# Transposing the keys behind the transposed heads instead of between outer products and scores

## The chip, the cores and the metric

One core of one Trainium2 chip. The metric is device time of one execution in microseconds (us); smaller is better. The engines are TensorE (PE; its weight loads are listed apart as PEld), VectorE (DVE), ScalarE (ACT), GpSimd (POOL) and SyncE (SP, which only starts transfers here).

## What is computed

Eight sequences of 1024 tokens with 128 features. A layer norm gives `xn`; the result is `x` plus a causal linear attention of 16 heads (64 wide) plus a mixture of 8 experts with the two best chosen per token. The attention is:

```
q = q / max|q|,  k = k / max|k|                  # over the sequence, per head
kv   = cumsum(k[..., :, None] * v[..., None, :]) # running sum of outer products
num  = cumsum(v) + einsum('bhnd,bhnde->bhne', q, kv)
den  = arange(1, n+1) + einsum('bhnd,bhnd->bhn', q, cumsum(k))
x = x + (num / den[..., None]) @ Wo.T + bo + moe(xn)
```

## The kernel before

The attention runs in 64 steps `g`, one per chunk of 128 tokens; `b = g // 8` is the sequence and `c = g % 8` the chunk in it. While step `g` is worked on, the projections for the next sequence (`fill`, `norms`, `logits`) are spread over the steps of this one. After the 64 steps comes the expert part, a hardware loop over tiles of 256 sorted tokens.

Every engine has its program written out by hand, in order; the engines meet only by semaphores. On PE one step with `c` from 0 to 5 runs, in this order: `heads_from(g)` (the old state times the queries, L1401 and L1409, and the masked scores times the values, L1420), `values(g+2)`, sometimes `transpose_x`, `project(g-1)` (L1457), `outer(g+1)` (keys times values, 64 products, L1435), `keys(g+2)` (16 transposes of the keys, L1369), `scores(g+2)` (64 products, L1383; 128 where `c` is 0), `norms` (L1322), four `fill`s (L1283 to L1285), and `turn(g)` (16 transposes of the finished heads, L1446). With `c` = 6 there are no scores; `c` = 7 has a branch of its own with another order.

The 64-wide products use a quarter of the PE array each (shape 64*64 in the rows), the two kinds of transposes a half (64*128), `norms` 128*32, projections and fills the whole (128*128).

`keys(g)` writes two PSUM banks; ACT's `keys_out(g)` (L659) copies them to `kn`, of which there is one copy, and `outer(g)` reads it. `turn(g)` writes two banks; ACT's `heads_out(g)` (L670) copies them to `numT`, which `project(g)` reads. The eight PSUM banks are given out in turn: `psum_order` lists every use of a bank in PE's order, use number n takes bank n mod 8, and `wait_bank` lets it wait until use n - 8 has been copied out. So a moved use changes which copy each of its neighbours waits for.

DVE copies fills, masks the scores (L928), divides the heads (L936 to L945) and adds the outer products to the state (L963). POOL scatters normalised tokens, sorted by expert, to memory (L519), and in the last sequence the padding too (L570); the expert part begins when these have landed.

Of the kernel before, what the change touches and what calls it, by code (L numbers as in the profile page):

```python
# [10 lines left out]
C = B * N // P  # L11
# [25 lines left out]
def build(nc, x, wkq, wv, wo, bo, rw, gate_up_w, down_head, down_tail, out):  # L37
# [9 lines left out]
    with ctx:  # L47
# [194 lines left out]
        def uses_x(G):  # L242
            return [("x", G)]
# [10 lines left out]
        def uses_KT(g):  # L254
            return [("KT", g, 0), ("KT", g, 1)]
# [13 lines left out]
        def uses_T(g):  # L269
            return [("T", g, 0), ("T", g, 1)]  # L270

        def psum_order():

            for j in range(2):
                yield from uses_x(j)
            for j in range(NCP):
                yield from uses_fills(j, 0)
                yield from uses_logits(j)
                if j < 2:
                    yield from uses_x(j + 2)  # L280
                if j == 3:
                    yield ("VC", 0)
                if j > 0:
                    yield from uses_norm(j - 1, 1)
                yield from uses_fills(j, 1)
                yield from uses_norm(j, 0)
            yield from uses_V(0)
            yield from uses_norm(3, 1)
            yield from uses_V(1)
            yield from uses_KT(0)  # L290
            yield ("C", 0)
            yield from uses_S(0)
            yield from uses_D(0)
            yield from uses_KT(1)
            for g in range(C):
                b, c = g // CB, g % CB
                G, more = NCP * (b + 1) + c // 2, b < B - 1
                if c == 0 and g > 0:
                    yield ("O", g - 1)
                yield from uses_N(g)  # L300
                if c == CB - 1 and more:
                    yield from uses_norm(G, 0)
                    yield from uses_fills(G, 1)
                    yield from uses_V(g + 2)
                    yield from uses_norm(G, 1)
                    yield ("O", g - 1)
                    yield from uses_T(g)
                    yield ("C", b + 1)
                    yield from uses_D(g + 1)
                    yield from uses_KT(g + 2)  # L310
                    yield from uses_S(g + 1)
                    continue
                if g + 2 < C:
                    yield from uses_V(g + 2)
                if c in (0, 2, 4, 5) and more:
                    yield from uses_x(G + (c == 5))
                if c == 6 and more:
                    yield ("VC", b + 1)
                if c > 0:
                    yield ("O", g - 1)  # L320
                if g + 1 < C:
                    yield from uses_D(g + 1)
                if g + 2 < C:
                    yield from uses_KT(g + 2)
                if c == 0:
                    yield from uses_S(g + 1)
                if c < CB - 2:
                    yield from uses_S(g + 2)
                if c == rank_at(b):
                    yield ("R", b)  # L330
                if more:
                    if c > 0:
                        yield from uses_norm(G - 1 + c % 2, 1 - c % 2)
                    yield from uses_fills(G, c % 2)
                    if c % 2 == 0:
                        yield from uses_logits(G)
                yield from uses_T(g)
            yield ("tile",)
            yield ("O", C - 1)

# [286 lines left out]
        def _(act):  # L627
# [28 lines left out]
            def keys_out(g):  # L656
                act.wait_ge(a_KT, g + 1)
                for par in range(2):
                    act.activation(kn[:, par].rearrange("p h e -> p (h e)"), pbank("KT", g, par)[:], ACT.Copy).then_inc(e_kn, 1)  # L659
# [7 lines left out]
            def heads_out(g):  # L667
                act.wait_ge(a_T, g + 1)
                for t in range(2):
                    act.activation(numT[:, :, halves(t)], pbank("T", g, t)[:].rearrange("p (h i) -> p h i", i=DH),  # L670
                                   ACT.Copy).then_inc(e_nT, 1)
# [52 lines left out]
            for g in range(C):  # L724
                b, c = g // CB, g % CB
                G, more = NCP * (b + 1) + c // 2, b < B - 1
                if c > 0:
                    heads_out(g - 1)
                if c == CB - 1 and more:
                    if b < B - 2:  # L730
                        normalise(CB * (b + 2))
                        normalise(CB * (b + 2) + 1)
                    for f in range(4, 8):
                        square(G, f)
                    values_out(g + 2)
                    scale_root(b + 1)
                    heads_out(g)
                    scale_q(b + 1, 0)
                    keys_out(g + 2)
                    scale_q(b + 1, 1)  # L740
                    scale_q(b + 1, 2)
                    continue
                if g + 2 < C:
                    values_out(g + 2)
                if c in (0, 2, 4, 5) and more:
                    x_hi(G + (c == 5))
                if c == rank_at(b):
                    act.wait_ge(s_mm, b + 1)
                    act.activation(mm[:], mm[:], ACT.Exp).then_inc(s_exp, 1)
                if g + 2 < C:  # L750
                    keys_out(g + 2)
                if c + 3 < CB:
                    scale_q(b, c + 3)
                if c == 5 and b < B - 2:
                    batch_root(b + 2)
                if c == 5 and b == B - 2:
                    act.preload_act_table(ACT.Sqrt)
                if c in (1, 3, 4) and more:
                    n = c + 1 if c < 4 else c + 2
                    normalise(CB * (b + 1) + n)  # L760
                    normalise(CB * (b + 1) + n + 1)
                if more:
                    for f in range(4):
                        square(G, 4 * (c % 2) + f)
                if b == B - 1 and c in (5, 6):
                    if c == 5:
                        act.wait_ge(a_N, 2 * (g - 1) + 2)
                        act.wait_ge(f_te, 1)
                    for e in range(4 * (c - 5), 4 * (c - 5) + 4):
                        act.wait_ge(f_w[e], 16)  # L770
                        act.activation(guh[:, e], gu[:, e], ACT.Copy).then_inc(f_wh, 1)
# [505 lines left out]
        def _(pe):  # L1277
# [207 lines left out]
            for g in range(C):  # L1485
                b, c = g // CB, g % CB
                G, more = NCP * (b + 1) + c // 2, b < B - 1
                if c == 0 and g > 0:
                    project(g - 1)
                heads_from(g)  # L1490
                if c == CB - 1 and more:
                    norms(G, 0)
                    for f in range(4, 8):
                        fill(G, f)
                    values(g + 2)
                    norms(G, 1)
                    project(g - 1)
                    turn(g)
                    spread(b + 1)
                    outer(g + 1)  # L1500
                    keys(g + 2)
                    scores(g + 1)
                    continue
                if g + 2 < C:
                    values(g + 2)
                if c in (0, 2, 4, 5) and more:
                    transpose_x(G + (c == 5))
                if c == 6 and more:
                    sums(b + 1)
                if c > 0:  # L1510
                    project(g - 1)
                if g + 1 < C:
                    outer(g + 1)
                if g + 2 < C:
                    keys(g + 2)
                if c == 0:
                    scores(g + 1)
                if c < CB - 2:
                    scores(g + 2)
                if c == rank_at(b):  # L1520
                    rank(b)
                if more:
                    if c > 0:
                        norms(G - 1 + c % 2, 1 - c % 2)
                    for f in range(4):
                        fill(G, 4 * (c % 2) + f)
                    if c % 2 == 0:
                        logits(G)
                turn(g)
            wait_bank(pe, "tile")  # L1530
            pe.wait_ge(f_xt[0], 16)
            for h in range(2):
# [106 lines left out]
```

## Time and profile before

| | |
|---|---|
| median of 3 runs | 1239.43 us (1237.39 to 1242.34) |
| span of the profiled execution | 1242.8 us |
| PE, DVE, ACT, POOL busy | 93%, 72%, 58%, 26% |
| steps with c of 0 to 5, in sequences 1 to 6 | about 12 to 15 us each |
| attention, from the first step to the last scatter | about 62 to 936 us |

In the rows a time is in us from the start of the span. A row of the timeline gives the start of the first instruction of a group, the time that the group covers, engine, line, operation, output<-inputs, tile of the array, shape and count; ends of matmuls are modelled, so a group's length is read from its start to the start of the next. "issue" is time in which PE waited for nothing that the profile shows.

### The profile page before, as it was taken

To read this page: it belongs to the slowest core of one execution; us is meant where nothing else is said; L and a number is where in the kernel's file an instruction comes from. 1 tells how busy PE (TensorE), PEld (TensorE's weight loads), DVE (VectorE), ACT (ScalarE), POOL (GpSimd) and SP (SyncE) were. 2 spreads that over 40 slices of the span, in tenths; PEclk is the share of its full clock that TensorE was granted. 3 is DMA by queue.
4 is the path that set the end of the run, shared out by engine and by line. 5 is a ranking of instruction groups with operands and counts; after the bars stand their busy time and mean duration, and the time that the engine had idled before them with its cause. 6 is when DMAs were issued, how large, how long until landed. Compare 5 with 4: busy or idle time off the path is not lost.

```text
span 1242.8 us, 58424 instructions
## 1 busy us (share of the span) xinstructions
PE 1160.1 (93%) x24428; PEld 1034.6 (83%) x24429; DVE 898.1 (72%) x2511; ACT 716.8 (58%) x1700; POOL 322.8 (26%) x459
## 2 busy tenths in 40 slices
PE   6899999999999999999999999999997999999990
PEld 5688888878887888788888878887887999999990
DVE  6888778877887787788878878877883444444445
ACT  5576566646765665656466656656553555555550
POOL 4000111111111111111111111132472555545551
PEclk9999999999999999999999999999997999999995
DMA  7000000000000000000000000001235777777788
GB/s 245 1 4 6 12 12 12 14 12 12 15 12 12 12 17 12 12 12 13 14 12 15 12 12 15 14 21 54 61 105 184 263 266 272 261 270 265 261 299 338
DMA packets 58759, 107.56 MB, mean 87 GB/s; under 512 B 8944, under 2 KB 29552, under 8 KB 58544
## 3 DMA queue, kind: packets, MB, share of 16 engines
q1 hardware_dynamic: 48096, 81.09, 18.9%
q0 software_dynamic: 9152, 19.06, 4.7%
q8 instruction: 178, 2.92, 1.0%
q10 hardware_dynamic: 1296, 4.19, 0.8%
q14 instruction: 37, 0.30, 0.1%
HBM read 28.67 MB, written 24.45 MB: 43 GB/s over the span
## 4 chain that ended last, share of the span: by engine, by line
PE 81%; DVE 10%; issue 3%; POOL 2%; DMA 2%; ACT 1%; SPq 0%; DVEq 0%; POOLq 0%; ACTq 0%
PE bank L1283 12%; PE bank L1285 10%; PE bank L1284 10%; PE bank L1457 8%; PE bank L1569 7%; PE bank L1383 6%; PE bank L1435 5%; PE bank L1322 4%; PE bank L1420 4%; PE bank L1409 4%; PE bank L1369 3%; PE bank L1446 2%; DVE qs L871 2%; PE bank L1401 2%; POOL sorted_tokens L570 1%
## 5 line engine op out<-in xcount | busy, mean ns | idle before, releaser
L515 POOL COPY xn<-meta 128x2 f32<-128x2 f32 x128 | 26.7, 209 | 657.5 <-PE bank L1420 292.8
L1240 DVE TENSOR_TENSOR aT<-bank,aT 128x256 f32<-128x256 f32 (+1 forms) x213 | 90.2, 423 | 146.0 <-ACT aT L786 140.9
L615 POOL DMA_INDIRECT expert_rows<-yt,wdi x142 | 137.3, 967 | 142.5 <-ACT yt L792 120.3
L659 ACT ACTIVATE kn<-bank 128x512 f32<-128x512 f32 x128 | 69.5, 595 | 145.5 <-PE bank L1369 145.5
L1283 PE MATMUL bank<-xTh,Wh 128*128 128x256 f32 x512 | 152.5, 298 | 0.6 <-DVE xs L865 0.6
L677 ACT ACTIVATE qs<-qs,cvec 128x128 f32<-128x128 f32 x480 | 146.1, 394 | 0.2 <-DVE cvec L920 0.2
L1284 PE MATMUL bank<-xTh,Wl 128*128 128x256 f32 x512 | 145.7, 285 | 0.0
L1285 PE MATMUL bank<-xTl,Wh 128*128 128x256 f32 x512 | 145.6, 284 | 0.0
L1283 PEld LDWEIGHTS bank<-xTh,Wh 128*128 128x128 f32 x512 | 98.6, 193 | 47.8 <-issue 44.7
L519 POOL DMA_INDIRECT sorted_tokens<-xn,slot x128 | 124.8, 975 | 52.1 <-POOL xn L515 49.8
L1283 PE MATMUL bank<-xtTh,cw 128*128 128x256 f32 (+1 forms) x426 | 132.3, 311 | 2.1 <-issue 1.8
L1457 PEld LDWEIGHTS bank<-WoT,numT 128*128 128x128 f32 x1024 | 122.4, 194 | 14.1 <-issue 11.9
L664 ACT ACTIVATE vaug<-bank 128x512 f32<-128x512 f32 x128 | 75.3, 596 | 99.2 <-PE bank L1285 94.1
L1457 PE MATMUL bank<-WoT,numT 128*128 128x128 f32 x1024 | 128.8, 279 | 0.2 <-ACT numT L670 0.2
L1285 PE MATMUL bank<-xtTl,cw 128*128 128x256 f32 (+1 forms) x426 | 121.0, 284 | 0.0
L1284 PE MATMUL bank<-xtTh,cw 128*128 128x256 f32 (+1 forms) x426 | 120.7, 283 | 0.0
L945 DVE TENSOR_TENSOR num<-bank,rden 64x256 f32<-64x256 f32 x256 | 108.0, 422 | 8.0
L786 ACT ACTIVATE aT<-bank 128x256 f32<-128x256 f32 (+1 forms) x213 | 81.6, 383 | 52.8 <-PE bank L1285 50.8
L1569 PE MATMUL bank<-dn,aT 128*128 (+1 forms) x864 | 108.9, 276 | 0.9 <-ACT yt L792 0.9
L653 ACT ACTIVATE sq<-qs 128x512 f32<-128x512 f32 x128 | 77.5, 629 | 52.6 <-DVE qs L871 43.7
L928 DVE SCALAR_TENSOR_TENSOR A<-bank,causal 128x512 f32<-128x512 f32 x128 | 81.8, 686 | 35.1 <-PE bank L1383 35.1
L1569 PEld LDWEIGHTS bank<-dn,aT 128*128 128x128 f32 (+1 forms) x864 | 103.3, 192 | 1.2 <-issue 1.1
(216 smaller groups left out, 2683.7 us busy)
## 6 DMA issues: line engine op xcount, KB each, us to landing
cw<-guh SPq DMA_DIRECT2D x71, 352.0 KB
cw<-gul SPq DMA_DIRECT2D x71, 352.0 KB
xt<-sorted_tokens SPq DMA_DIRECT2D x71, 132.0 KB, 2.2
er<-expert_rows SPq DMA_DIRECT2D x15, 512.0 KB, 7.0
xa<-in_x SPq DMA_DIRECT2D x8, 512.0 KB, 10.4
out<-xa ACTq DMA_DIRECT2D x7, 512.0 KB, 5.8
gu<-in_gate_up_w SPq DMA_DIRECT2D x8, 352.0 KB, 3.4
expert_rows<-yt,wdi POOLq DMA_INDIRECT x142, 2.3
```

The costliest lines, as they stand in the source:

```text
L519: pool.indirect_dma_start(xs_d, bass.IndirectOffsetOnAxis(ap=slot[:, g % XR, k:k + 1], axis=0), xn[:, g % XR, :], None).then_inc(c_out[k][ ...
L615: pool.indirect_dma_start(ys_d, bass.IndirectOffsetOnAxis(ap=wdi[:, q:q + 1], axis=0), yt[:, q, :], None).then_inc(f_sc[q], 16)
L677: last = act.activation(q_, q_, ACT.Copy, scale=cvec[:, p:p + 1])
L786: act.activation(aT[0:k, s, t, :], bank[1 + FT * s + t][0:k, 0:W], ACT.Silu).then_inc(f_sl, 1)
L928: dve.scalar_tensor_tensor(A[:, g % 2, par], pbank("S", g, par)[:].rearrange("p (h i) -> p h i", i=DH), 1.0, causal[:].unsqueeze(1).broadc ...
L945: last = dve.tensor_tensor(num[halves(t), 4 * hg:4 * hg + 4, 1, :], v[halves(1 - t), :, 0:DH], rden[halves(1 - t), hg, 1].unsqueeze(2).bro ...
L1240: last = dve.tensor_tensor(a_, bank[1 + FT * s + t][0:k, W:2 * W], a_, ALU.mult)
L1283: pe.matmul(dst, ah, bh, start=start, stop=False)
L1284: pe.matmul(dst, al, bh, start=False, stop=False)
L1285: return pe.matmul(dst, ah, bl, start=False, stop=stop)
L1457: last = pe.matmul(pbank("O", g)[:, 0:D], numT[:, p, :], WoT[:, p, :], start=(p == 0), stop=(p == HP - 1))
L1569: last = pe.matmul(bank[7][:, P * h:P * h + P], aT[0:k, s, t, P * h:P * h + P], dn[0:k, t, bass.ds(ex, 1), :].rearrange("p a f -> p (a f)" ...
```

## The change

The 16 transposes of the keys of chunk `g + 2` move from behind `outer(g+1)` to the end of the step, directly behind `turn(g)`. On ACT their copy moves from the middle of step `g` to the start of step `g + 1`, behind `heads_out`. The list of bank uses follows. Steps with `c` = 7 of the first seven sequences keep their order. No instruction is added or removed.

```diff
@@ psum_order
                 if g + 1 < C:
                     yield from uses_D(g + 1)
-                if g + 2 < C:
-                    yield from uses_KT(g + 2)
...
                 yield from uses_T(g)
+                if g + 2 < C:
+                    yield from uses_KT(g + 2)
@@ ScalarE
                 if c > 0:
                     heads_out(g - 1)
+                    if g + 1 < C:
+                        keys_out(g + 1)
...
-                if g + 2 < C:
-                    keys_out(g + 2)
                 if c + 3 < CB:
                     scale_q(b, c + 3)
@@ TensorE
                 if g + 1 < C:
                     outer(g + 1)
-                if g + 2 < C:
-                    keys(g + 2)
                 if c == 0:
                     scores(g + 1)
...
                 turn(g)
+                if g + 2 < C:
+                    keys(g + 2)
```

## Rows read from the trace of the kernel before

**Rows 1.** The page: PE's busy time (section 1) and the instruction queue (section 3).
```profile
PE 1160.1 (93%) x24428; PEld 1034.6 (83%) x24429; DVE 898.1 (72%) x2511; ACT 716.8 (58%) x1700; POOL 322.8 (26%) x459
...
q8 instruction: 178, 2.92, 1.0%
```

**Rows 2.** Waits of PE, 70 to 857 us: who, total us, times, longest.
```profile
PE bank L1322 <- ACT sq L653: 8.0, 7, 1.3
PE bank L1420 <- issue: 8.0, 8, 1.4
...
PE bank L1383 <- issue: 2.4, 4, 1.0
```

**Rows 3.** Timeline of PE, from one step (g = 25) into the next.
```profile
424.56 0.71 PE L1369 MATMUL bank<-ident,ks 64*128 64x64 f32 x16
...
426.36 1.07 PE L1322 MATMUL bank<-sq,nsel 128*32 128x512 f32 x8
...
430.42 0.71 PE L1446 MATMUL bank<-ident,num 64*128 64x64 f32 x16
431.06 0.30 PE L1401 MATMUL bank<-VC,sel 64*64 64x260 bf16 x4
```

**Rows 4.** The same step in windows some ns wide: instructions at the joins.
```profile
424.40 0.23 PE L1435 MATMUL bank<-vaug,kn 64*64 64x65 f32 x4
...
424.67 0.41 PE L1369 MATMUL bank<-ident,ks 64*128 64x64 f32 x8
...
425.05 0.23 PE L1369 MATMUL bank<-ident,ks 64*128 64x64 f32 x2
...
425.31 0.41 PE L1383 MATMUL bank<-qs,ks 64*64 64x64 f32 x15
...
430.90 0.23 PE L1446 MATMUL bank<-ident,num 64*128 64x64 f32 x2
...
431.60 0.23 PE L1409 MATMUL bank<-st,qs 64*64 64x65 f32 x4
431.66 0.28 PE L1401 MATMUL bank<-VC,sel 64*64 64x260 bf16 x4
```

**Rows 5.** Timeline of PE in a step with c = 6 (no scores).
```profile
493.24 0.71 PE L1369 MATMUL bank<-ident,ks 64*128 64x64 f32 x16
493.89 1.06 PE L1322 MATMUL bank<-sq,nsel 128*32 128x512 f32 x8
```

**Rows 6.** Timelines of ACT, PE and DVE: copies behind the turned heads; c = 7.
```profile
431.79 1.07 ACT L670 ACTIVATE numT<-bank 128x512 f32<-128x512 f32 x2
434.27 1.29 ACT L664 ACTIVATE vaug<-bank 128x512 f32<-128x512 f32 x2 [1.41 <-PE bank L1285]
...
505.35 2.42 ACT L653 ACTIVATE sq<-qs 128x512 f32<-128x512 f32 x4 [4.20 <-DVE qs L871]
...
433.27 0.50 PE L1283 MATMUL bank<-Wvh,xTh 128*128 128x512 f32 x1
...
436.86 0.85 PE L1435 MATMUL bank<-vaug,kn 64*64 64x65 f32 x41
...
428.37 2.85 DVE L871 COPY qs<-bank 128x512 f32<-128x512 f32 x4
```

**Rows 7.** Waits of POOL, 857 to 945 us, and DVE's timeline there.
```profile
POOL blank L547 <- DVE meta L1041: 21.4, 1, 21.4
...
POOL sorted_tokens L519 <- PE bank L1420: 0.5, 1, 0.5
...
864.58 2.48 DVE L928 SCALAR_TENSOR_TENSOR A<-bank,causal 128x512 f32<-128x512 f32 x4 [0.50 <-PE bank L1383]
...
877.64 1.29 DVE L928 SCALAR_TENSOR_TENSOR A<-bank,causal 128x512 f32<-128x512 f32 x2 [0.26 <-PE bank L1383]
```

**Rows 8.** Six and a half steps: stretch, length, busy time (instructions) of each engine, PEclk.
```profile
416.20:498.90 82.70, 81.35 (x2032) 70.17 (x2028) 67.94 (x192) 49.53 (x107) 13.87 (x24) 1.00 0.05 14
```

## The prediction

> **What bounds the kernel now.** I read the page first, then PE's waits, then PE's timeline of one step, then that of ACT, DVE and POOL around the moved work. The page has PE busy 93% of the span [rows 1]; the stretch of six and a half steps has it busy 81.35 of 82.70 us at the full granted clock [rows 8]. PE's waits from the second step to the last sequence are few: ACT's squares once per sequence (8.0 us in all, in the c = 7 steps, which keep their order) and "issue" [rows 2]. So through the attention PE never lacks data for long. A step is as long as its PE instructions need one behind the other, and what counts is how closely they follow: start to start, joins included. In the last sequence that ends: POOL waits 21.4 us for DVE's routing, and from there scatters almost without a break until the expert part can begin; PE held it up by 0.5 us only [rows 7]. What PE wins after that point is worth next to nothing.
>
> **Part 1, the joins.** Within a run of one tile shape PE goes on without a break. Products of 64*64 come four at a time, a set every 0.06 us (431.60 to 431.66, across a change of line, inputs and even type, with waits between them) [rows 4]. Where the shape changes there is a break, and the first set after it is slow as well. The keys' transposes (64*128) stand between two groups of 64*64: from the last set of outer products (424.40) to the second set of scores (425.31) it is 0.91 us [rows 4]. Without the keys these are two sets, 0.12 us. Taken out: 0.79 us.
>
> At the end of the step they come behind `turn`, transposes of the same shape and form [rows 3]. Their pairs are (425.05 - 424.67) / 6 = 0.063 us apart [rows 4], so eight pairs add 0.51 us if the join costs nothing. The break from transposes to the heads (430.90 to 431.06, 0.16 us) [rows 4] is there before and after, only with other transposes ahead of it. Net per step with c of 0 to 5: 0.79 - 0.51 = 0.28 us. There are 42 such steps in the first seven sequences: 11.8 us. With c = 6 the keys stand between outer products and norms, two shapes that break anyway; 493.24 to 493.89, 0.65 us, goes and 0.51 comes [rows 5]: 0.14 us in 7 steps, 1.0 us. In the last sequence DVE waits for scores 0.50 and 0.26 us on its way to the routing [rows 7]; scores arrive 0.79 us sooner behind their outer products, so that wait can go, but PE itself gains only 0.56 in two steps: 0.5 us. Sum 13.3 us.
>
> The rows of before have no outer product next to a score, nor a turned head next to a key. The bounds of a join: the 0.06 us pace of the next 64*64 set, and a full break as at the shape changes. With full breaks at both new joins nothing is saved. I take the pace: the row at 431.60 is nearest in shape, line change and waits. The lower end for the gain is 0, the upper 13.3.
>
> **Part 2, the stream of instructions.** The "issue" waits sit in the runs of 64*64 products, eight of them (8.0 us, the longest 1.4) in L1420 [rows 2]. The instruction queue explains them: 178 packets of 2.92 MB in all [rows 1] are 16 KB each, and PE's 48,857 instructions account for most of them, so a packet is some 280 instructions, 140 products with their loads. At a set of four every 0.06 us such a packet is gone in about 2.1 us. The run inside `heads_from` is 136 products long, and it loses 8.0 us in 55 steps, 0.15 us each. Outer products and scores, 128 products, are broken today by keys and lose 2.4 us [rows 2]. Joined they are a second run of nearly the same length. Bounds: no more stalls than now (0), or as many as in the heads: 42 x 0.15 = 6.1 us lost. I take the middle, 3.0 us, because the packets' borders fall anywhere and the slow projection just ahead gives some lead. The Trainium skill says on the page "Runtime: NRT & Kernel Launch", section Instruction fetch mechanics, that instructions are fetched in blocks ahead of their use and that the cost of crossing into the next block is mostly hidden. By the Trainium skill's rule the 3.0 us would not be lost; the stalls in L1420 speak against it for dense runs [rows 2].
>
> **Part 3, ACT and the banks.** `keys_out` (1.07 us like `heads_out`'s two copies [rows 6]) now follows `heads_out`. ACT there ends at 432.86 and idles 1.41 us until values come at 434.27 [rows 6], so the copies fit. Behind them are queued `values_out`, `x_hi` and the scaling of queries; the first would wait for PE anyway. With c = 7 ACT idles 4.20 us before the squares [rows 6] and hides it too. `outer(g+2)` needs the keys only behind values and projection, at 436.86 [rows 6], while the copy would end at 432.86 + 1.07 = 433.93: 3 us of cover. Without the cover each step would be longer by at most 1.1 us. The bank order shifts by two places. The use that loses most is `values(g+3)`: its banks were those of a fill and now are those of `turn(g)`, so it waits for `heads_out`. The first copy ends near 432.4 and PE gets to the values at 433.27 [rows 6], 0.5 us later still with keys ahead: 0.9 to 1.4 us in hand. The heads now wait for the copies of the last fills; the last of these ends at 428.37 + 2.85 = 431.22, and PE gets to the second half of the heads, which needs it, some 0.6 us after 431.06 and 0.5 more with keys ahead [rows 3, 6]. Both at nothing. SP and POOL pass nothing: no transfer moves, and the semaphores on which POOL paces itself come no later.
>
> **Sum.** 13.3 - 3.0 = 10.3 us off the profiled execution: 1242.8 to 1232.5. That span is 3.4 us above the median of the runs; the same gain from 1239.4 gives 1229.1 us.
>
> **Rivals.**
> 1. The stream keeps up in the joined run: no loss, 1239.4 - 13.3 = 1226.1. For it: 47 of today's 55 runs in the heads don't stall. Against it: rows 2. 14%. The rule from the Trainium skill's page "Runtime: NRT & Kernel Launch", named above, would have it so.
> 2. The joins are no cheaper, since `scores` and `keys` each begin with bank waits, and the number of breaks stays: gain 0, stalls up to 3, about 1241. For it: every break in the rows lies at a change of group. Against: the join at 431.60, also a change of group with a wait. 8%.
> 3. Slower: the joined run starves. It is about one packet long, so one border falls into or near every one. If one in two (24) stalls for 1.0 us, the mean in L1420 [rows 2], that is 24 - 13.3 = 10.7 slower, 1250. It decides from 13 new stalls (even) and 20 (slower by over 0.5%). Against: the heads, as long, stall in 8 of 55. 5%.
> 4. The clock: key and head transposes make 1.0 us in one piece, twice today's. If the granted clock fell to 1.2 GHz for them in each of 49 steps it would add 49 us, 1278. For it: nothing in the rows; the clock stays at 1.00 over steps with 32 transposes each [rows 8]. The Trainium skill's page "TensorE: Matmul & The Clock Gate", Part 4, says that transposes do not count as work for the clock as matmuls do; by it this would be the danger of the move. 3%.
> 5. `values` waits for `heads_out`: if ACT's squares ran 1.4 us later than in rows 6 the cover would be gone; at 0.3 us in each of 24 odd steps, 7 us given back, 1236. 5%.
>
> **How the numbers follow.** Forecast 65%, 1229.1, between 1226 and 1233 by the bounds of part 2; the lower bound of part 1 lies with rival 2. A measurement of this kernel can tell about 0.5%, 6.2 us, from no change. Faster by more: most of the forecast (58 of its 65), rival 1 whole: 72%. Within: 7 of the forecast, rivals 2 and 5, less what these have beyond the bound, and a part in which only half of the joins get cheaper: 18%. Slower: rivals 3 and 4 and what is left of 2: 10%. The range reaches from 1224.5, rival 1 and the scatter of the runs, to 1238, half the joins and the full loss of part 2.
>
> **What would show it.** In the timeline of the changed kernel: first set of scores 0.06 us after the last set of outer products, first pair of keys 0.06 us after the last of the turned heads; steps of c 0 to 5 shorter by 0.28 us where no "issue" falls; the "issue" waits of L1383 and L1435 up from 2.4 to about 5 us; no wait of L1283 (values) on `numT`; the scatters of the last sequence released about 10 us sooner, and their own length unchanged. Wrong would be: breaks of 0.15 us at the new joins (rival 2), more than 13 new "issue" waits (rival 3), a granted clock below 1.00 in the steps (rival 4).

## The result, and the profile after

The changed kernel took 1226.15 us (median of 4 runs, 1221.66 to 1227.94) beside 1240.43 us for the kernel before (4 runs, 1237.39 to 1242.34). The ratio is 0.9879, 95% interval 0.9853 to 0.9904: 14.3 us faster. The forecast was 10.3 us less, 1229.1 us. Run again as `moved`, on another chip, the same kernel took 1230.89 us beside 1242.98: ratio 0.9901 (0.9886 to 0.9917), 12.1 us faster. The profiled execution of the first group took 1221.66 us with a span of 1219.9, and it is the fastest of its four; that will matter.

The page of the changed kernel answers to [rows 1]. Instructions, packets and bytes of the instruction queue are as before.

```profile
PE 1140.4 (93%) x24428; PEld 1022.9 (84%) x24429; DVE 890.1 (73%) x2511; ACT 714.5 (59%) x1700; POOL 321.9 (26%) x459
...
q8 instruction: 178, 2.92, 1.0%
```

PE's timeline of one step with c = 1 in which no "issue" falls (g = 33; the step of [rows 3 and 4], g = 25, is of the same kind):

```profile
525.66 1.17 PE L1435 MATMUL bank<-vaug,kn 64*64 64x65 f32 x64
526.64 1.11 PE L1383 MATMUL bank<-qs,ks 64*64 64x64 f32 x64
527.68 1.07 PE L1322 MATMUL bank<-sq,nsel 128*32 128x512 f32 x8
...
531.75 0.71 PE L1446 MATMUL bank<-ident,num 64*128 64x64 f32 x16
532.29 0.66 PE L1369 MATMUL bank<-ident,ks 64*128 64x64 f32 x16
532.89 0.30 PE L1401 MATMUL bank<-VC,sel 64*64 64x260 bf16 x4
```

From the start of the turned heads to the next heads it is now 1.14 us (531.75 to 532.89), before 0.64 [rows 3]: 0.50 came on, 0.51 was forecast. From the first outer product to the norms the rows give 2.02 us (525.66 to 527.68). In the kernel before, a step of the same kind (g = 41) has, in the same view:

```profile
650.08 1.16 PE L1435 MATMUL bank<-vaug,kn 64*64 64x65 f32 x64
651.18 0.71 PE L1369 MATMUL bank<-ident,ks 64*128 64x64 f32 x16
651.82 1.21 PE L1383 MATMUL bank<-qs,ks 64*64 64x64 f32 x64
652.96 1.07 PE L1322 MATMUL bank<-sq,nsel 128*32 128x512 f32 x8
```

That is 2.88 us: 0.86 went, 0.79 was forecast. Net 0.36 us in this step instead of 0.28. Two windows some ns wide show the new joins (the first row of a pair is the group cut by the window's start, the second the first instructions behind the join):

```profile
526.59 0.24 PE L1435 MATMUL bank<-vaug,kn 64*64 64x65 f32 x4
526.64 0.47 PE L1383 MATMUL bank<-qs,ks 64*64 64x64 f32 x20
...
532.11 0.35 PE L1446 MATMUL bank<-ident,num 64*128 64x64 f32 x6
532.29 0.29 PE L1369 MATMUL bank<-ident,ks 64*128 64x64 f32 x3
```

The last set of four outer products starts at 526.59, the scores at 526.64. Three pairs of turned heads start at 532.11, so one pair every 0.06 us, and the first pair of keys starts at 532.29, on the same beat. There is no break at either join.

Where the span went, cut at the first heads of g = 1, 56 and 63, which the timelines of the three executions give (us):

| stretch | before | after | `moved` |
|---|---|---|---|
| start to g = 1 | 75.0 | 73.6 | 75.5 |
| g = 1 to g = 56 | 782.6 | 764.1 | 771.6 |
| of it "issue" waits (how many) | 10.4 (12) | 10.4 (16) | 15.3 (21) |
| of it wait for ACT's squares | 8.0 | 5.1 | 5.3 |
| g = 56 to g = 63 | 70.2 | 68.7 | 68.5 |
| g = 63 to the end | 315.0 | 313.6 | 313.4 |

PE's waits between g = 1 and g = 56, first of the first profile after, then of `moved` (who, total us, times, longest):

```profile
PE bank L1420 <- issue: 8.0, 12, 0.9
PE bank L1322 <- ACT sq L653: 5.1, 7, 1.0
PE bank L1350 <- DVE R L913: 2.7, 7, 0.4
PE bank L1383 <- issue: 2.1, 3, 1.0
```

```profile
PE bank L1420 <- issue: 11.5, 13, 1.2
PE bank L1322 <- ACT sq L653: 5.3, 7, 1.0
PE bank L1383 <- issue: 3.2, 7, 0.9
```

Two things in these tables were not forecast: the wait for the squares fell from 8.0 to 5.1 us, though the steps with c = 7 kept their order, and the "issue" waits came to 10.4 us in one execution of the changed kernel and to 15.3 in another. What is left of the stretch without "issue" waits is 772.2, 753.7 and 756.3 us; this net length is the measure used below. No wait of L1283 on `numT` is in the list. The granted clock in the six steps from 520.08 us, which answers to [rows 8], is 1.00 (stretch, length, busy time of each engine, PEclk):

```profile
520.08:602.72 82.64, 82.36 (x2176) 71.20 (x2172) 70.24 (x205) 52.72 (x113) 14.63 (x26) 1.00 0.05 13
```

The gain reached the end of the kernel. POOL's release by the routing, at 881.90 us in the kernel before, is at 861.03, the wait itself hardly changed [rows 7], and the last scatter starts 50.6 us behind it (51.1 before):

```profile
861.03 0.98 POOL L547 MEMSET blank<- 128x1056 f32 x1 [20.52 <-DVE meta L1041]
```

### The profile page after: what moved, and what is told of

Read it like the earlier page. It is cut to its first block, busy times and chain, and to the rows that moved or that the text cites. A ratio compares the mean times of both kernels' runs of the same rounds, so it can differ in the third digit from the quotient of the medians.

```text
span 1219.9 us, 58424 instructions
## 1 busy us (share of the span) xinstructions
PE 1140.4 (93%) x24428; PEld 1022.9 (84%) x24429; DVE 890.1 (73%) x2511; ACT 714.5 (59%) x1700; POOL 321.9 (26%) x459
## 4 chain that ended last, share of the span: by engine, by line
PE 79%; DVE 11%; issue 3%; DMA 3%; POOL 3%; ACT 1%; SPq 0%; DVEq 0%; POOLq 0%; ACTq 0%
PE bank L1283 12%; PE bank L1285 10%; PE bank L1284 10%; PE bank L1457 8%; PE bank L1569 8%; PE bank L1435 5%; PE bank L1383 5%; PE bank L1420 4%; PE bank L1322 4%; PE bank L1409 4%; PE bank L1446 2%; PE bank L1369 2%; DVE qs L871 2%; PE bank L1401 2%; POOL sorted_tokens L570 1%
## 5 line engine op out<-in xcount | busy, mean ns | idle before, releaser
L1283 PE MATMUL bank<-xTh,Wh 128*128 128x256 f32 x512 | 152.0, 297 | 0.6 <-DVE xs L865 0.6
L653 ACT ACTIVATE sq<-ks 128x512 f32<-128x512 f32 x128 | 78.6, 631 | 122.8 <-DVE ks L871 113.6
L1283 PEld LDWEIGHTS bank<-xTh,Wh 128*128 128x128 f32 x512 | 98.2, 192 | 47.5 <-issue 39.4
L1283 PE MATMUL bank<-xtTh,cw 128*128 128x256 f32 (+1 forms) x426 | 132.0, 310 | 2.8 <-issue 1.9
L1457 PEld LDWEIGHTS bank<-WoT,numT 128*128 128x128 f32 x1024 | 122.1, 193 | 14.3 <-issue 12.1
L1284 PEld LDWEIGHTS bank<-xTh,Wl 128*128 128x128 f32 x512 | 98.4, 192 | 0.0
```

Source lines behind the costliest of these rows:

```text
L653: act.activation(sq[:, f % 4], src[:, G % NCP, 2 * (f % 4):2 * (f % 4) + 2, :].rearrange("p h i -> p (h i)"), ACT.Square).then_inc(e_sq, 1)
L1283: pe.matmul(dst, ah, bh, start=start, stop=False)
L1284: pe.matmul(dst, al, bh, start=False, stop=False)
L1457: last = pe.matmul(pbank("O", g)[:, 0:D], numT[:, p, :], WoT[:, p, :], start=(p == 0), stop=(p == HP - 1))
```

## The experiments

**Are the joins the cause?** Two kernels put one foreign product back into one join each, a product of the whole array (128*128, 8 columns, bf16) whose result is overwritten. If the change of shape is what costs, each should give back about what the join gained; if the gain comes from the moved copies on ACT or from the banks, it should stay.

```diff
+            def whole(job):
+                wait_bank(pe, *job)
+                pe.matmul(pbank(*job)[:, 0:E], ones[:], before[:, 0:E], start=True, stop=True)
@@ brk_os: behind outer(g + 1), ahead of scores; 48 places
+                if c < CB - 2 and g + 2 < C:
+                    whole(("S", g + 1 if c == 0 else g + 2, 0))
@@ brk_tk: behind turn(g), ahead of keys; 55 places
+                    whole(("KT", g + 2, 0))
```

> The changed kernel once more, beside the others of this call. Theory J (joins of equal tile shapes): about 1226 us, as before; a run of 64*64 from outer products into scores with 0.04 us from the last product to the first score, keys 0.06 us behind the turned heads. Theory O (the gain comes from the new order of copies on ScalarE and of the banks, not from the joins): the same 1226 us, so this run is the base for the next three.

> The changed kernel with one 128*128 bf16 product of 8 columns between outer products and scores in the 48 steps with c of 0 to 5. Nothing else moves. Theory J: the shape changes twice again; 0.15 us into it and some 0.10 out, 0.05 for the slow first set, less the 0.04 of the smooth join: 0.26 us a step, 12.5 us in all, so about 1238.5. Theory O: only the place of one more small instruction, 0.04 to 0.06 us a step, 2 to 3 us: about 1229.

> The changed kernel with one 128*128 bf16 product of 8 columns between the turned heads and the keys, at all 55 places. Theory J: 0.15 us in, 0.10 out, 0.05 for the slow first pair, less the 0.06 of the smooth join: 0.24 us a step, 13 us, about 1239. Theory O: 2 to 3 us, about 1229.

`moved`: 1230.89 us, told above. `brk_os`: 1243.17 us, ratio to the kernel before 1.0004 (0.9992 to 1.0017). `brk_tk`: 1243.14 us, 0.9994 (0.9981 to 1.0008). Each gives up all of the gain, 12.3 us more than `moved` on the same chip. PE's timeline of a step with c = 2, of `brk_os` and then of `brk_tk`:

```profile
431.94 1.17 PE L1435 MATMUL bank<-vaug,kn 64*64 64x65 f32 x64
433.04 0.18 PE L1453 MATMUL bank<-before,ones 128*128 128x8 bf16 x1
433.15 1.16 PE L1383 MATMUL bank<-qs,ks 64*64 64x64 f32 x64
```

```profile
440.17 0.72 PE L1446 MATMUL bank<-ident,num 64*128 64x64 f32 x16
440.82 0.18 PE L1453 MATMUL bank<-before,ones 128*128 128x8 bf16 x1
440.93 0.71 PE L1369 MATMUL bank<-ident,ks 64*128 64x64 f32 x16
441.57 0.30 PE L1401 MATMUL bank<-VC,sel 64*64 64x260 bf16 x4
```

The outer products take 1.10 us until the foreign product starts, and 0.98 in the changed kernel until the scores do. From the turned heads to the heads it is 1.40 instead of 1.14. The shortest steps with c of 1 to 5 are 13.07, 13.66, 13.21, 13.67 and 13.29 us in `brk_os`, 12.81, 13.39, 12.93, 13.41 and 13.02 in `moved`: 0.26 to 0.28 each. In `brk_tk` they are 0.22 to 0.28 longer than in `moved`. So the price of a break is shown. Not all of the 12.3 us is that price, though: between g = 1 and g = 56 the net length of `brk_os` is 8.3 us above that of `moved` (764.6), its "issue" waits are 3.4 us fewer, and in the last sequence it is 6.3 us slower (74.8 for 68.5), 2.3 us of which are "issue" waits of that stretch. In `brk_tk` the net length is 9.9 us above, the "issue" waits are 1.6 us fewer, and the last sequence is 5.6 us slower. Part of the loss in the last sequence may have nothing to do with breaks: the kernel before takes 70.2 us there, and 74.3 when only its stream of instructions is moved (n = 32, below). That the total meets the expectation is partly chance.

**Is it the shape, or merely another product?** The control puts four products of 64*64 with 8 columns into the same 48 places as `brk_os`, so the shape never changes. They go to two banks; a first form of it, `ctl_os`, with all four in one bank, gave no result.

```diff
+            def quarters(job):
+                for par in range(2):
+                    wait_bank(pe, *job[:2], par)
+                for t in range(2):
+                    for par in range(2):
+                        pe.matmul(pbank(*job[:2], par)[halves(t), 0:E], ones[halves(par), 0:DH],
+                                  before[halves(par), 0:E], start=True, stop=True)
@@ behind outer(g + 1), ahead of scores
+                if c < CB - 2 and g + 2 < C:
+                    quarters(("S", g + 1 if c == 0 else g + 2, 0))
```

> The control for the first broken join: at the same 48 places between outer products and scores, four 64*64 bf16 products of 8 columns into the two banks that the scores write next, a set of the shape that stands there anyway. Theory J (the change of shape costs): one more set of 0.06 us a step, 2.9 us over the changed kernel, about 1231 to 1234. Theory X (any foreign instruction or type between the two costs): 12 us more, as with the 128*128 product, about 1243.

It took 1239.08 us (12 runs, 1230.61 to 1242.18), ratio 0.9961 (0.9941 to 0.9980). By its time this decides nothing: some 8 us above `moved`, between the two expectations, with single runs 12 us apart. One of its three fastest executions has a trace, and that tells more.

```profile
429.81 0.65 PE L1435 MATMUL bank<-vaug,kn 64*64 64x65 f32 x32
430.27 0.19 PE L1456 MATMUL bank<-before,ones 64*64 64x8 bf16 x4
430.30 1.14 PE L1383 MATMUL bank<-qs,ks 64*64 64x64 f32 x64
```

The foreign set and the scores are 0.03 us apart, where in `brk_os` it is 0.11. The shortest steps are 12.85, 13.45, 12.99, 13.47 and 13.09 us with c of 1 to 5, so 0.04 to 0.07 more than in `moved`, about a fifth of what the product of another shape costs. So four more products in a run of one shape cost a beat, and one product of another shape costs a break. The net length is 759.9 us against 756.3; what made the slower runs slow is not known, since they left no trace.

**Where does the gain at the squares come from?** In `c6old` the step with c = 6 keeps the order of before: keys behind the outer products, their copy on ACT there too; all else is the changed kernel.

```diff
                 if g + 1 < C:
                     outer(g + 1)
+                if c == CB - 2 and g + 2 < C:
+                    keys(g + 2)
...
                 turn(g)
-                if g + 2 < C:
+                if g + 2 < C and c < CB - 2:
                     keys(g + 2)
```

> The changed kernel, but in the 7 steps with c of 6 the keys and their copy stay where they were before. Theory D (keys ahead of the last chunk's heads give VectorE half a microsecond to finish what it is late with, so PE waits less for the squares in the c = 7 step): the wait of L1322 on squares goes back from 5.1 us (first profile of the changed kernel) to 8.0 in all, and with the 1.0 us of the joins the time is 2.5 to 4 us longer. Theory N (that wait shrank for another reason): it stays at 5 us, and the time is 1 us longer.

```profile
PE bank L1424 <- issue: 9.3, 10, 1.2
PE bank L1326 <- ACT sq L655: 8.1, 7, 1.3
PE bank L1387 <- issue: 3.7, 5, 1.2
```

PE's waits between g = 1 and g = 56 (lines are four further down in this kernel): the squares cost 8.1 us again, as before. In time it is 1231.75 us, ratio 0.9912 (0.9893 to 0.9930), 0.9 us above `moved` on another chip, which is within the scatter; 2.5 to 4 us were expected. In the steps that differ it can be seen: those with c = 6 and 7, without "issue" waits, take 223.7 us in all, and 220.5 in `moved`, so 3.2 us come back there. The mechanism can be read in the timelines. With c = 7 PE waits for squares that ACT makes from what DVE has copied. Keys behind `turn` hold PE's heads back by 0.5 us, but not DVE, which is copying the last fills. The same step with c = 7 (g = 31) on PE, in the kernel before and in the changed one:

```profile
498.94 0.30 PE L1401 MATMUL bank<-VC,sel 64*64 64x260 bf16 x4
...
507.92 1.06 PE L1322 MATMUL bank<-sq,nsel 128*32 128x512 f32 x8 [1.24 <-ACT sq L653]
```

```profile
489.16 0.31 PE L1401 MATMUL bank<-VC,sel 64*64 64x260 bf16 x4
...
497.93 1.06 PE L1322 MATMUL bank<-sq,nsel 128*32 128x512 f32 x8 [1.03 <-ACT sq L653]
```

On ACT the squares start 6.41 us after these heads in the kernel before (498.94 to 505.35 [rows 6]) and 6.20 us after them in the changed one (489.16 to 495.36), although the copies of the keys (L659) now stand ahead of them:

```profile
489.33 1.07 ACT L670 ACTIVATE numT<-bank 128x512 f32<-128x512 f32 x2
490.29 1.08 ACT L659 ACTIVATE kn<-bank 128x512 f32<-128x512 f32 x2
491.24 0.89 ACT L640 ACTIVATE xn<-xa,nmr,rstd 128x128 f32<-128x128 f32 x2
495.36 2.42 ACT L653 ACTIVATE sq<-qs 128x512 f32<-128x512 f32 x4 [3.23 <-DVE qs L871]
```

So PE's wait is 0.21 us shorter here. ACT still idles 3.23 us, so the copy of the keys is hidden.

**What do the "issue" waits depend on?** Both kernels were run with n products of 64*64 (f32, 8 columns) added where PE first waits for data, so that all that follows sits further on in the stream of instructions. Each product left two records (PE x24492 for x24428 with n = 32), so n = 32, 64 and 96 move the stream by 128, 256 and 384 instructions, twice what the expectations say.

```diff
             pe.wait_ge(s_const, 15)
+            for n in range(32):      # 64 and 96 in the others
+                pe.matmul(bank[NB - 1][0:DH, 0:E], ident[0:DH, 0:DH], ident[0:DH, 0:E], start=True, stop=True)
             transpose_x(0)
```

> The kernel before with 32 small products on PE in the first idle wait, so that every later instruction stands 64 places further on. Theory F (the issue waits are instruction blocks that come too late): the waits change their steps, the sum from 70 us to the last sequence is 7 to 10 us (10.4 unshifted). Theory P (they belong to places in the program): the same steps and lines as unshifted. The time within 3 us of before under both.

> The changed kernel with the same 32 products ahead. Theory F: issue waits in other steps than unshifted, 9 to 12 us in the sum, some 2 to 3 more than the kernel before with the same shift. Theory P: the same steps and lines as unshifted.

> The kernel before with 64 small products on PE in the first idle wait, every later instruction 128 places further on. Theory F (instruction blocks): issue waits of 10 to 13 us from 70 us to the last sequence, in steps of their own. Theory P (places in the program): as unshifted.

> The changed kernel, 128 places further on. Theory F: 14 to 17 us of issue waits, about 4 more than the kernel before at the same shift, with more of them in L1383 (4 to 5 us). If the joined run costs nothing in blocks, the two kernels have the same sum within 2 us.

> The kernel before, 192 places further on. Theory F: 13 to 15 us of issue waits. Theory P: as unshifted.

> The changed kernel, 192 places further on. Theory F: 17 to 19 us of issue waits, 4 to 5 more than the kernel before at the same shift, 5 to 7 of it in L1383. If the joined run costs nothing in blocks: the same sum within 2 us.

> The kernel before once more, for its profile. Theory F' (the joins gave 16 us and late instruction blocks took some 5 back): from the second step to the last sequence 9 to 10.5 us of issue waits again, against 14 to 16 in most profiles of the changed kernel, and 771 to 772.5 us of that stretch without them, against 754 to 757. Theory L (the first profile of before was a lucky one): issue waits of 14 us or more here too, so the change took none.

One execution each. The times were 1243.82 and 1236.41 us (n = 32, before and after), 1246.89 and 1236.13 (64), 1260.46 and 1246.95 (96); the unchanged kernel before, run again, took 1240.26. Some of these times belong to the added products, not to the stalls: g = 1 of the kernel before begins at 75.0 us without them and at 89.7 with n = 96. The stretch from g = 1 to g = 56 is free of that. The steps with an "issue" wait, from the traces of the kernel before:

```
n = 0    6  8  9 14 17 23 25 31 33 34 42 44
again    6  9 15 17 23 25 31 34 42 51
n = 32   3  8 16 20 24 28 32 37 40 45 48 55
n = 64   6  9 14 17 23 31 34 39 42 51 53 55
n = 96   3  8 16 20 24 28 32 37 40 45 48 55
```

With n = 32 and 96 the very same twelve steps stall; with n = 64 nine of twelve are steps of n = 0 or its repeat. The pattern comes back when the stream moves by 256 instructions. So blocks of 256 instructions, one packet of 16 KB, set where stalls can be. The packets agree: from 200 to 800 us PE ran 29,364 matmuls and weight loads in the kernel before, and its instruction queue moved 117 packets, so 251 in each besides the instructions that only wait. The packets' own times in the traces also tell what a stall waits for: in all 154 "issue" waits of the ten traces below, PE went on 2.1 to 2.9 us after the transfer of the queue's last packet had begun, while a run of 64*64 uses up 256 instructions, 32 sets of four products with their loads, in 1.9 us (32 x 0.06). How long a stall is, and whether one happens, still differs between executions of one kernel. "Issue" waits and net length, us:

| | issue, before | issue, after | net, before | net, after |
|---|---|---|---|---|
| n = 0 | 10.4 | 10.4 | 772.2 | 753.7 |
| n = 0, again | 8.2 | 15.3 | 770.5 | 756.3 |
| n = 32 | 10.3 | 16.2 | 771.2 | 756.7 |
| n = 64 | 8.9 | 14.8 | 772.4 | 754.2 |
| n = 96 | 9.8 | 16.3 | 771.1 | 757.3 |
| mean | 9.5 | 14.6 | 771.5 | 755.6 |

With the stream moved, the changed kernel loses 5.9, 5.9 and 6.5 us more than the kernel before. So its extra stalls are no matter of where the blocks' borders happen to fall. The one execution without extra loss is the first, the fastest run of its group. PE's waits with n = 32, of the kernel before and of the changed one, show where they sit when the borders fall into the joined run:

```profile
PE bank L1420 <- issue: 5.1, 5, 1.3
PE bank L1383 <- issue: 5.0, 6, 1.3
```

```profile
PE bank L1420 <- issue: 9.0, 10, 1.3
PE bank L1383 <- issue: 6.7, 7, 1.6
```

No version in these runs beat the changed kernel.

## Why the prediction was right or wrong

**Part 1, the joins: right in kind, a little small in size.** Outer products and scores follow each other on the beat, so do turned heads and keys, and a foreign shape put into either join takes 0.22 to 0.28 us per step back. The term was 0.28 us per step. Steps without a stall got shorter by 0.35 us with c = 1 (13.16 to 12.81, medians over ten traces), 0.34, 0.38, 0.44 and 0.36 with c = 2 to 5. The 0.79 us itself was right: from the last set of outer products to the second set of scores the traces give 0.91 us before and 0.11 now. With c = 1, 3 and 5 the excess lies mainly at the end of the scores: 64 of them ran 1.14 us up to the norms before (651.82 to 652.96) and 1.04 now; half of that is the slow first set, which is in the 0.79, and the other half a pause of some 50 ns late in the run, which was not counted. With c = 4 the excess lies ahead of the outer products; why is not known. With c = 0 the term was too large: 12.06 to 11.87, 0.19 us. The join gave its part there too (1.03 us before, 0.22 now). What is missing lies inside the 128 scores, which run 2.25 us up to the next fill, before 2.10 (638.34 to 640.44):

```profile
512.23 1.16 PE L1435 MATMUL bank<-vaug,kn 64*64 64x65 f32 x64
513.27 2.31 PE L1383 MATMUL bank<-qs,ks 64*64 64x64 f32 x128
515.52 0.39 PE L1283 MATMUL bank<-xTh,Wh 128*128 128x256 f32 x1
```

Two windows some ns wide show the place, three quarters through the run:

```profile
514.72 0.46 PE L1383 MATMUL bank<-qs,ks 64*64 64x64 f32 x5
514.87 0.31 PE L1383 MATMUL bank<-qs,ks 64*64 64x64 f32 x4
```

The product behind that of 514.72 starts only at 514.87. The steps g = 40 and 48 have the same pause at the same place; what ends it is not shown. With c = 6 it is 0.14 us (13.57 to 13.43), as forecast. The 0.5 us of the last sequence became 1.0 (from g = 56 to POOL's release 24.3 us before, 23.3 after).

**Part 2, the stream of instructions: mis-sized, and the loss in another place.** That a denser stream loses more to late instructions held; the value and the place didn't. The forecast took 3.0 us lost, the middle of 0 and 6.1; the mean over five executions of each kernel is 14.6 - 9.5 = 5.1 us, and 5.9 to 6.5 in the moved streams, at the upper bound. The argument that the slow projection gives the fetch some lead was no reason to halve it. The place was wrong: L1383 and L1435 together were to rise from 2.4 to about 5 us. As means over the five executions they show 3.5 us before and 4.5 after, and the heads (L1420) 5.5 and 9.5: of the 5.1 us some 4 arose in the heads, where the forecast put nothing. What it left out can be counted in its own rows: keys break the shape, but they are instructions too. With them the run from outer products to scores was 64 + 16 + 64 = 144 products long and is now 128, while turned heads, keys and heads grew from 16 + 136 = 152 to 168. That fits the place of the loss, but no run tried it by itself. And a packet is 256 instructions, not 280. The Trainium skill says on its page "Runtime: NRT & Kernel Launch", section Instruction fetch mechanics, that the cost of crossing into the next block is mostly hidden. The traces agree as to the number: 10 to 21 waits for 152 packets in that stretch. But these few cost 8.2 to 16.3 us in every execution of either kernel, and the measurement decides.

**Part 3, ACT and the banks at nothing: missed on the good side.** No new wait came from ACT: none of `values` on `numT`, and the copy with c = 7 is hidden. But "at nothing" overlooked that keys at the end of c = 6 run while PE would later wait for the squares anyway. That wait went from 7.6 us (mean of the five executions before; 8.0, 8.1, 6.9, 8.0, 6.8) to 5.3 (5.1, 5.3, 5.7, 5.0, 5.6): 2.2 us gained, and `c6old` gives it back in the trace.

**The sum.** For g = 1 to g = 56 the forecast was 12.8 us gained at the joins, the step g = 0 included. The net length fell by 771.5 - 755.6 = 15.9 us. By the steps that is 11.7 us with c = 1 to 5, 1.4 with c = 0 and 0.8 with c = 6, so 13.9 at the joins, and 2.0 with c = 7, where the squares are waited for. By the steps without a stall it would be 35 x 0.374 = 13.1 with c = 1 to 5; why the others gained less stays open. Against it stand 5.1 us of stalls instead of 3.0. So 15.9 - 5.1 = 10.8 us and some 1.0 in the last sequence, near the forecast 10.3, because a gain and a loss, each larger than forecast, met. The 12.1 and 14.3 us of the two groups of runs are not far above that sum of 11.8; the one trace of the first group has few stalls, and whether its other three executions had too is open.

**The rivals.** The stream keeps up (1): refuted by the mean over five executions, though its time, 1226.1, is that of the first group. The first trace by itself, with 10.4 us of "issue" on both sides, would have spoken for it. Joins no cheaper (2): refuted by the windows. The joined run starves (3): 16 to 21 waits instead of 10 to 12, not 13 more at 1.0 us. The clock falls (4): 1.00 with 32 transposes in one piece, so the danger that the Trainium skill's page "TensorE: Matmul & The Clock Gate", Part 4, would give this move did not show. `values` waits (5): not seen.

## What to carry to other kernels

Put groups of one tile shape next to each other on PE when engines and buffers allow; here a break cost about 0.26 us each time, and ordering alone gave 1%. A longer dense run of small products also uses up instructions faster than they arrive, so count a loss at the blocks' borders, and take the mean of several executions for it: one profile can miss it altogether. When work moves to the end of a step, look for the next wait that it now overlaps with, and count it among the instructions of the run in front of which it now stands: most of the loss here arose in the heads behind the moved keys.

## What was not expected of the hardware

Stalls of PE for instructions come with a period of 256 instructions: moving the stream by 256 gives nearly the same stalled steps, by 128 or 384 another set, and those two are equal. Each stall ended 2.1 to 2.9 us after the last packet's transfer had begun. Their sum differs by up to 5 us between executions of one kernel (10.4 and 15.3 us) that has the same instructions in the same places. The control's twelve runs lie 12 us apart (1230.61 to 1242.18), which the stalls could explain, but only one of them has a trace. A small f32 product leaves two records in the trace.
